# Later edge packing, a zero fill on VectorE, interleaved edge loads, and a looped expert stage with a shorter ring

### What does this kernel compute?

```python
edge_index = jnp.stack([src, dst])
x = x + _L0_gnn_ref(_layernorm(x), edge_index, ...)       # 4 heads, softmax over each node's edges
x = x + _L0_ffn_ref(_layernorm(x)[None], ...)[0]          # 6 experts, the top 2 of each node
x = x + _L1_gnn_ref(_layernorm(x), edge_attr_64, ...)     # 1 head
x = x + _L1_ffn_ref(_layernorm(x)[None], ...)[0]          # 8 experts, all of them

# in _L1_gnn_ref:
f = jnp.concatenate([x[src], edge_attr], axis=-1) @ W1.T  # edge_attr: 106250 x 64
el = (f * att_l).sum(-1)                                  # one number for each edge
score = jax.nn.leaky_relu(er + el)
```

### What was edited?

Six edits, which compute the same:

- in `rows(0)`, VectorE packs the edges after the unit table is made and no longer in the fourth group of nodes; SyncE stores the packed tables after all groups, ahead of the unit table
- in `rows(1)`, VectorE clears `acc` with a memset, after the weights are made; ScalarE did it with a broadcast copy
- in `attention(1)`, the 8 loads of `pack` and the 8 of `qe` alternate
- in `picked_experts`, the ring for the chunks of `edge_attr` has 4 buffers and not 8
- there the slots of SyncE, TensorE, ScalarE and VectorE run through `paced`: 4 slots, then a hardware loop over 44 in bodies of 4, then 9 slots
- SyncE's wait for the ring there is followed by one more semaphore increment (`held`)

```diff
--- before.py
+++ after.py
@@ -264,11 +264,11 @@
                         with sp.Fori(0, (NG - 9) // 4) as it:
                             for r in range(4):
                                 slot(it * 4 + (4 + r), r, it + 1)
+                        for i in range(NG - 5, NG + 2):
+                            slot(i, i % 4, i // 4)
                         sp.wait_ge(S("pack_made"), 1)
                         sp.dma_start(pack_d[0:E, :].rearrange("(p c) k -> p c k", p=EP), pack_t[:, :, :]).then_inc(S("pack_out"), 16)
                         sp.dma_start(dst_d[:, 0:E].rearrange("k (p c) -> p k c", p=EP), hl[:, :, :]).then_inc(S("pack_out"), 16)
-                        for i in range(NG - 5, NG + 2):
-                            slot(i, i % 4, i // 4)
                         sp.wait_ge(S("units_made"), 1)
                         sp.dma_start(unit_d.rearrange("(p k) t -> p k t", p=P), unit_t[:, :, :]).then_inc(S("unit_out"), 16)
                         sp.dma_start(ubase_d.rearrange("(p k) -> p k", p=P), ub[:, :]).then_inc(S("unit_out"), 16)
@@ -391,8 +391,6 @@
                         if grouped(i, 0):
                             act.wait_ge(S(p + "ag"), i * GT + GT)
                             nc.scalar.activation(sd[:, r, :], ag[:, r, :, 1], ACT.Sqrt, bias=eps_ln[0:TN, :]).then_inc(S(p + "sd"), 1)
-                    if l == 1:
-                        nc.scalar.activation(acc[:, :], ones[0:TN, 0:1].broadcast_to([TN, acc.shape[1]]), ACT.Copy, scale=0.0)
                     run(act, slot)
 
                 @block.vector
@@ -430,6 +428,7 @@
                             nc.vector.tensor_copy(wext[:, k, 0:D], bank[k][:, 0:D])
                             nc.vector.tensor_copy(wext[:, k, D:D + 1], bank[2 + k][:, 0:1])
                         nc.vector.tensor_copy(wext[:, :, D + 1:D + 2], attr[:, :, :]).then_inc(S(p + "wext"), 1)
+                        nc.vector.memset(acc[:, :], 0.0)
                     v.wait_ge(S(p + "bias"), 16)
 
                     def count(t):
@@ -492,14 +491,6 @@
                         if l == 0 and grouped(i, 0):
                             for u in range(GT):
                                 count(i * GT + u)
-                        if l == 0 and isinstance(i, int) and i == 3:
-                            v.wait_ge(S("src_in"), 16)
-                            nc.vector.tensor_copy(pack_t[:, :, 0], src_t[:, :])
-                            nc.vector.tensor_copy(pack_t[:, :, 1].bitcast(F32), dstf[:, :])
-                            nc.vector.tensor_scalar(lo_i[:, :], dst_t[:, :], P - 1, None, ALU.bitwise_and).then_inc(S("lo"), 1)
-                            v.wait_ge(S("lo"), 1)
-                            nc.vector.tensor_copy(hl[:, 1, :], lo_i[:, :])
-                            nc.vector.tensor_tensor(hl[:, 0, :], dst_t[:, :], lo_i[:, :], ALU.subtract).then_inc(S("pack_made"), 1)
                     run(v, slot)
                     if l == 0:
                         n = [0]
@@ -533,6 +524,14 @@
                         nc.vector.tensor_scalar(ub[:, :], jf[:, :], float(TN), None, ALU.mult)
                         nc.vector.tensor_copy(unit_t[:, :, 0], sf2[:, :])
                         nc.vector.tensor_copy(unit_t[:, :, 1], jf[:, :]).then_inc(S("units_made"), 1)
+
+                        v.wait_ge(S("src_in"), 16)
+                        nc.vector.tensor_copy(pack_t[:, :, 0], src_t[:, :])
+                        nc.vector.tensor_copy(pack_t[:, :, 1].bitcast(F32), dstf[:, :])
+                        nc.vector.tensor_scalar(lo_i[:, :], dst_t[:, :], P - 1, None, ALU.bitwise_and).then_inc(S("lo"), 1)
+                        v.wait_ge(S("lo"), 1)
+                        nc.vector.tensor_copy(hl[:, 1, :], lo_i[:, :])
+                        nc.vector.tensor_tensor(hl[:, 0, :], dst_t[:, :], lo_i[:, :], ALU.subtract).then_inc(S("pack_made"), 1)
 
                         accv = acc[:, :].rearrange("p (t w) -> p t w", w=W)
                         v.wait_ge(S(p + "evac"), NG)
@@ -655,9 +654,7 @@
                                 s = sp.snap(regs[0][u], min_val=0, max_val=E)
                                 sp.dma_start(pack[:, r, u * C:(u + 1) * C, :],
                                              pack_d[bass.ds(s, UE), :].rearrange("(p c) k -> p c k", p=P)).then_inc(S(p + f"pack_in{r}"), 16)
-                            if l == 1:
-                                for u in range(U):
-                                    s = sp.snap(regs[0][u], min_val=0, max_val=E)
+                                if l == 1:
                                     sp.dma_start(qe[:, r, u * C:(u + 1) * C],
                                                  q_d[bass.ds(s, UE)].rearrange("(p c) -> p c", p=P)).then_inc(S(p + f"q_in{r}"), 16)
                         if has(i, 1):
@@ -1740,9 +1737,8 @@
             w2c = sb(p + "w2c", [P, 2, 2, D], F32, sc)
             EB = 17
             NE = EC // EB
-            ER = 8
-            ea_t = acc[:, 0:ER * EB * AE].rearrange("p (r c f) -> p r c f", r=ER, c=EB)
-            qp = acc[:, ER * EB * AE:(ER + 2) * EB * AE].rearrange("p (r c f) -> p r c f", r=2, c=EB)
+            ea_t = acc[:, 0:4 * EB * AE].rearrange("p (r c f) -> p r c f", r=4, c=EB)
+            qp = acc[:, 4 * EB * AE:6 * EB * AE].rearrange("p (r c f) -> p r c f", r=2, c=EB)
             q_t = sb(p + "q_t", [EP, EC], F32, sc)
             ea_v = a["edge_attr_64"].rearrange("(p c) f -> p c f", p=EP)
             assert NE * EB == EC and NE <= XTILES - 2 and NE % 4 == 2
@@ -1754,8 +1750,7 @@
                 return not isinstance(i, int) or i >= k
 
             def run(eng, slot):
-                for i in range(XTILES + 3):
-                    slot(i, i % 4, i // 4)
+                paced(eng, slot, XTILES + 3, 4, 4, 9)
 
             def half(k, m):
                 return bank[k][:, m * XT:(m + 1) * XT]
@@ -1765,9 +1760,10 @@
                 def _(sp):
                     def slot(i, r, t):
                         if not isinstance(i, int) or i < NE:
-                            if late(i, ER):
-                                sp.wait_ge(S(p + "q_mul"), i - ER + 1)
-                            sp.dma_start(ea_t[:, i % ER, :, :], ea_v[:, bass.ds(i * EB, EB), :]).then_inc(S(p + f"ea_in{i % ER}"), 16)
+                            if late(i, 4):
+                                sp.wait_ge(S(p + "q_mul"), i - 3)
+                                held(sp, p + "q_seen")
+                            sp.dma_start(ea_t[:, r, :, :], ea_v[:, bass.ds(i * EB, EB), :]).then_inc(S(p + f"ea_in{r}"), 16)
                         if has(i, 3):
                             sp.wait_ge(S(p + "y"), i - 2)
                             held(sp, p + "y_seen")
@@ -1891,10 +1887,10 @@
                             nc.vector.tensor_tensor(y[:, r3, :, :], bank[6 + r3][:, :].rearrange("p (u d) -> p u d", u=2),
                                                     bo[:, bass.ds(e, 1), :].broadcast_to([P, 2, D]), ALU.add).then_inc(S(p + "y"), 1)
                         if not isinstance(i, int) or i < NE:
-                            v.wait_ge(S(p + f"ea_in{i % ER}"), i // ER * 16 + 16)
+                            v.wait_ge(S(p + f"ea_in{r}"), t * 16 + 16)
                             if late(i, 2):
                                 v.wait_ge(S(p + "q_sum"), i - 1)
-                            nc.vector.tensor_tensor(qp[:, r % 2, :, :], ea_t[:, i % ER, :, :], ue_bc[:, :].unsqueeze(1).broadcast_to([EP, EB, AE]),
+                            nc.vector.tensor_tensor(qp[:, r % 2, :, :], ea_t[:, r, :, :], ue_bc[:, :].unsqueeze(1).broadcast_to([EP, EB, AE]),
                                                     ALU.mult).then_inc(S(p + "q_mul"), 1)
                             v.wait_ge(S(p + "q_mul"), i + 1)
                             nc.vector.tensor_reduce(q_t[:, bass.ds(i * EB, EB)], qp[:, r % 2, :, :], AX.X, ALU.add).then_inc(S(p + "q_sum"), 1)
```

### Where does the old version spend its time?

How to read it: one execution, slowest core, us unless ns; L and a number is a source line. 1 busy time by engine, 2 the same in 40 slices (tenths; PEclk the granted TensorE clock), 3 DMA queues, 4 the chain that set the end, 5 groups by cost and what they waited for, 6 DMA issues and landing times. The chain is left out here.

```text
span 4519.6 us, 72577 instructions
## 1 busy us (share of the span) xinstructions
PE 3345.5 (74%) x16240; PEld 2523.8 (56%) x16240; DVE 2669.4 (59%) x8449; ACT 1569.3 (35%) x4383; POOL 2042.6 (45%) x2095
## 2 busy tenths in 40 slices
PE   4366666666666789966366666666668999999999
PEld 3244444444444577744244444444447888888888
DVE  7489999999987866546356565656555322222221
ACT  2233333333332123332233333333323433343333
POOL 0377777777770033346677777777740000000000
PEclk9667777777776579977677777777778999999999
DMA  3344444444454135534444444444451000000000
GB/s 98 92 105 106 106 107 106 107 107 106 107 98 86 37 122 171 163 102 116 96 107 107 105 106 106 105 106 106 106 66 60 8 5 7 7 5 7 5 7 7
DMA packets 382598, 369.83 MB, mean 82 GB/s; under 512 B 249324, under 2 KB 309388, under 8 KB 382242
## 3 DMA queue, kind: packets, MB, share of 16 engines
q0 software_dynamic: 107072, 272.84, 24.4%
q1 hardware_dynamic: 272774, 92.39, 8.5%
q10 hardware_dynamic: 2396, 0.84, 0.1%
HBM read 324.13 MB, written 41.59 MB: 81 GB/s over the span
## 5 line engine op out<-in xcount | busy, mean ns | idle before, releaser
L687 POOL DMA_INDIRECT g_G<-rows,g_pack x1856 | 1807.9, 974 | 771.7 <-issue 487.0
L720 PE MATMUL bank<-g_G,g_MB 128*125 128x260 f32 x1856 | 663.3, 504 | 230.4 <-DVE acc L926 229.2
L926 DVE SCALAR_TENSOR_TENSOR acc<-acc,g_c,bank 125x65 f32 (+1 forms) x2320 | 618.5, 316 | 146.3 <-PE bank L720 71.1
L720 PE MATMUL bank<-g_G,g_M 128*125 128x257 f32 x1856 | 633.5, 489 | 20.7 <-DVE acc L926 20.5
L1367 DVE SCALAR_TENSOR_TENSOR X<-bank,e_cw,X 125x256 f32 (+1 forms) x400 | 175.2, 479 | 795.8 <-PE bank L1193 795.8
L720 PEld LDWEIGHTS bank<-g_G,g_MB 128*125 128x125 f32 x1856 | 422.8, 246 | 373.2 <-DVE acc L926 265.9
L1263 ACT ACTIVATE e_h<-bank,e_bi_c,e_sc_c 128x250 f32<-128x250 f32 x800 | 403.6, 555 | 560.6 <-PE bank L1184 422.3
L791 ACT ACTIVATE g_mt_d<-bank,unode 125x256 bf16<-125x256 f32 x928 | 381.9, 461 | 444.7 <-PE bank L705 444.5
L720 PEld LDWEIGHTS bank<-g_G,g_M 128*125 128x125 f32 x1856 | 418.1, 241 | 147.4 <-DVE acc L926 26.2
L1193 PE MATMUL bank<-e_w,e_h 128*125 128x256 f32 x1600 | 379.0, 380 | 3.1 <-ACT e_h L1263 3.1
L1184 PE MATMUL bank<-e_h,e_w 128*128 128x250 f32 x1600 | 377.8, 378 | 1.2 <-ACT e_h L1263 1.2
(11 more groups left out here) (299 smaller groups left out, 4151.2 us busy)
## 6 DMA issues: line engine op xcount, KB each, us to landing
g_G<-rows,g_pack POOLq DMA_INDIRECT x1856
acc<-in_edge_attr SPq DMA_DIRECT2D x50, 531.2 KB
g_pack<-edge_pack SPq DMA_DIRECT2D x928, 2.0 KB
g_drow<-edge_dst SPq DMA_DIRECT2D x928, 1.0 KB
expert_out<-x_y SPq DMA_DIRECT2D x54, 256.0 KB
g_qe<-edge_q SPq DMA_DIRECT2D x464, 1.0 KB
rows<-acc SPq DMA_DIRECT2D x25, 253.9 KB
rows<-n_T SPq DMA_DIRECT2D x25, 251.0 KB
```

The lines of the kernel that those rows point to most:

```text
L687: nc.gpsimd.indirect_dma_start(G[:, r, q, :], None, rows_d[l], bass.IndirectOffsetOnAxis(ap=pack[:, r, q, 0:1], axis=0)).then_inc(S(p + f" ...
L720: mm_ = nc.tensor.matmul(sum_bank(r, k, u)[0:TN, 0:HW], left, G[:, rk, q, :], start=(c == 0), stop=(c == C - 1))
L926: ins = nc.vector.scalar_tensor_tensor(at, at, c1[:, rk, u, h:h + 1], sum_bank(r, k, u)[0:TN, h * W:(h + 1) * W], ALU.mult, ALU.add)
```

### How fast was the old version?

| what | value |
|---|---|
| time, median of 3 | 4530.92 us (4521.36 to 4540.86) |
| profiled execution | 4521.36 us, span 4519.6 us |
| stage `rows(0)` | about 0 to 167 us |
| stage `picked_experts` | about 1625 to 1975 us: PE busy 315.4, DVE 195.6, POOL 97.3 us |
| stage `rows(1)` | about 1975 to 2155 us: PE busy 99.6, DVE 101.8, POOL 124.2 us |
| stage `attention(1)` | about 2155 to 3480 us: PE busy 852.6, DVE 761.2, POOL 902.9 us |

### What happened to the run time?

The kernel now needs 0.74% more time.

| | median | range | runs |
|---|---|---|---|
| before | 4537.55 us | 4521.36 to 4544.81 | 6 |
| after | 4569.77 us | 4560.88 to 4574.28 | 6 |

The ratio is 1.0074, 95% interval [1.0057, 1.0091]: slower by about 33 us. The profiled spans are 4519.6 us before and 4559.4 us after, 39.8 us apart, so this pair of profiles shows some us more than the medians do (32.2 us).

The account below looks back on a forecast made before the run. The prediction took the stages, separated by barriers, to add up, with TensorE nearly saturated in picked_experts. It summed 5 + 1 + 3.5 + 1 = 10.5 us on 4530.9 to about 4541 us and predicted 4540 us, range 4522 to 4562.

Parts of the forecast that it names:

- four terms: Added times in four stages: rows(0) +5 us, rows(1) +1 us, attention(1) +3.5 us, picked_experts +1 us.
- The fill of `acc` on VectorE: In rows(1), the memset takes 11 to 14 us, but VectorE, which idled 55.4 us there, catches up: +1 us.
- GpSimd should stall for 1 us at most: In rows(1), gathers run four groups ahead, so VectorE's later start should stall GpSimd 1 us at most.
- The loops in the expert stage: In picked_experts, the hardware loop adds register work to waits in 44 slots: +1 us.
- the 0.03 us a slot for register work: In picked_experts, the loop's register work at waits costs 0.03 us in each of 44 slots, +1 us.
- case for the other side: In picked_experts, 0.4 us in each of 44 slots (18 us) delays weight copies: about 4560 us; chance of slower 0.28.
- the ring does not bind: In picked_experts, SyncE's next chunk waits for y, and by then a ring of four is free as well.
- The packing behind the unit table: In rows(0), packed stores precede the unit table's: 2 us of issue and 3 us of transfers, +5 us.
- The interleaved loads: In attention(1), GpSimd's first gather waits for seven more loads, which take 3.94 us to issue: +3.5 us, once.

### Why was the prediction wrong?

The prediction was that the kernel would take 4540 us, 10 us more, and stay within half a per cent. It took 4569.77 us for 4537.55 us, ratio 1.0074 [1.0057, 1.0091], some 32 us more. (6.6 us of the distance to 4540 us are the kernel before, which had stood at 4530.92 us.) The direction was right, and two of the four terms were too small by a factor of ten or more: the clearing of `acc` by VectorE, because a memset and the gathers of GpSimd do not run side by side, and SyncE's loop in the expert stage. The three parts run alone gave +0.35% (the fill), +0.24% (the loops of the expert stage) and +0.22% (the packing and the interleaved loads): +0.81% together, which agrees with the whole within the intervals.

- **The fill of `acc` on VectorE: forecast +1 us, measured +0.35% [0.21, 0.48] alone (about 16 us), and +12.2 us in its stage. By the parts run alone this is the largest, though its interval overlaps that of the loops.** The prediction asked only whether VectorE, 11 to 14 us late, could catch up before GpSimd's ring of gathered rows ran full. That step was right: a fill of 13.7 us at the same place, which read its input from PSUM, left the time as it was (ratio 1.0004 [0.9995, 1.0013]). The step that failed is "GpSimd should stall for 1 us at most": it left out that the memset and the gathers don't run side by side. During the memset the issue of one gather took 14.55 us and not 1.2 us, and GpSimd, which issues gathers back to back for most of that stage, had no slack to make it good. With the fill moved and nothing else, one gather took 13.23 us and the stage 189.4 us for 177.0. A `tensor_tensor` with both inputs in SBUF held a gather for 14.21 us in the same way. ScalarE's fill of 11.04 us before, beside the same gathers, did not.
- The Trainium skill, in "SBUF — State Buffer", section "Who interferes with whom", says that VectorE and GpSimd share a pair of SBUF ports which the first to come holds for its whole instruction, that a VectorE instruction with two SBUF inputs contends with a GpSimd instruction that reads SBUF, and that one with at most one SBUF input outside a 2-port mode does not. The `tensor_tensor` and the fill from PSUM agree with these rules (14.21 us for a gather whose offsets lie in SBUF, and 1.19 us). The section also infers that `tensor_tensor` leaves the generation of descriptors alone; the 14.21 us speak against that for such a gather. The memset of this kernel, without an input, held the gather up all the same (14.55 us), so there the measurement decides. That the ports are the cause is the skill's account; the traces show only the held gathers.
- **The loops in the expert stage: forecast +1 us, measured +0.24% alone (about 11 us).** The step that failed is the 0.03 us a slot for register work. From the start of VectorE's bias add to SyncE's issue of the next chunk of `edge_attr` it was 1.22 us; in the loop it is 1.6 to 1.7 us, and 2.0 us where the loop turns. The prediction named this path, and as its case for the other side 0.4 us in each of 44 slots (18 us). The delay of a slot was of that size, and in sum 24 us over the stage, but only about half of it reached the time. It did so as idle time of TensorE, 37.6 us before the first products for 26.0, with the whole change of this stage alone. With SyncE alone in the loop the time rose by 0.21%, with the other three engines alone by nothing, and the ring of 4 was in both, so the statement that the ring does not bind held. With all loops kept and each chunk asked for one slot earlier the kernel ran at 0.9925 [0.9911, 0.9938] of before, and that idle time was 1.0 us: the loops cost time through late chunks, and the stage had been paying for late chunks before the change as well.
- **The packing behind the unit table: forecast +5 us, measured +9.7 us in its stage** (8.7 us when the packing was changed without the fill and the loops). The mechanism was right and the size was not. The prediction counted 2 us for issuing the packed stores, which took 0.6 us (0.28 and 0.34), and 3 us for 1.2 MB in front of the unit table's small stores; these were awaited 12.7 us and not 2.9 us, which is 9.8 us. The unit table itself was ready 4.4 us earlier, but SyncE waited for the packing before it stored it, so the second small store was issued at 155.9 us for 156.2 before, and nothing was gained. With the small stores put first, 6.0 of the 9.7 us were gone; the rest is hardly above the scatter of this stage in unchanged kernels (167.3 to 170.5 us).
- **The interleaved loads: forecast +3.5 us, once, measured 4.2 us** to the first gather (7.0 to 11.2 us), and 3.7 us without the fill and the loops, as argued.
- In the changed kernel's profile some of the expert stage's +15.8 us is a clock that fell to half behind TensorE's waits of 1.9 to 3.0 us (8 products in 3.05 us and not 1.97 us, granted clock 0.50 from 1750 to 1753 us). It did so in 6 of 54 tiles, for 2 before, 1 when only that stage was changed and up to 3 in other kernels. How much it adds to the time on average stays open.

### What carries over to other kernels?

Before work is moved to VectorE, look at what GpSimd does at that moment: beside the indirect gathers here a long memset or two-input operation cost nearly its full length (12 to 13 us for some 13.5), even where VectorE had time to spare. ScalarE's fill did not, nor did one with its input in PSUM and none in SBUF. A ring's depth says nothing about how early a load is asked for: follow the issuing queue's program order to the wait that stands in front of the load, since asking for each chunk one slot earlier took 0.75% off the whole kernel here, where halving the ring cost nothing. Small stores on which the next step waits go ahead of large ones in a queue.

### What did the hardware show that was not expected?

A VectorE memset of 13,000 elements in each partition (10.89 us, behind 2.65 us of idle time) held the issue of a GpSimd gather for 14.55 us. A two-input operation with a single repeated SBUF element as both inputs did the same (14.21 us), while a one-input operation from PSUM with the same SBUF output did not (1.19 us beside 13.69 us).

A SyncE loop over slots with two waits against a register made the issue of a DMA 0.4 to 0.5 us later in each slot and 0.8 us later at the turn (0.07 us of it by one more semaphore increment), while the loops of TensorE, ScalarE and VectorE showed no cost (ratio 0.9995).
